# Latents loop of a one-core attention kernel: the normalised context signalled in thirds

## The chip, the cores and the metric

One core of a Trainium2 chip runs the whole program. The metric is device time in microseconds, the median of several runs, beside one profiled execution whose trace every reading is from. TensorE is called PE in the rows, its weight loads PEld, VectorE DVE, ScalarE ACT, GpSimd POOL and SyncE SP.

## The reference

Four layers of cross attention, each with a feed-forward part, work on x (32 batches of 56 rows, 128 wide) against a context (32 batches of 1500 rows, 128 wide). The change lies in the fourth attention, where the 56 rows of a batch are latents that attend to the layer-normalised context and to themselves:

```python
def _L3_xattn_ref(x, latents, mask, ...):
    x = layer_norm(x, ln_x_w, ln_x_b)                # the context, 1500 rows a batch
    latents = layer_norm(latents, ln_l_w, ln_l_b)    # 56 rows a batch
    q = latents @ Wq
    kv = jnp.concatenate([x, latents], axis=1) @ Wkv
    k, v = jnp.split(kv, 2, axis=-1)
    q, k, v = map(to_heads, (q, k, v))               # 8 heads of 64
    q = l2norm(q) * q_scale
    k = l2norm(k) * k_scale
    sim = jnp.where(full_mask, jnp.einsum('bhid,bhjd->bhij', q, k) * SCALE, max_neg)
    attn = jax.nn.softmax(sim, axis=-1)
    out = jnp.einsum('bhij,bhjd->bhid', attn, v)
    return layer_norm(out @ Wo, ln_o_w, ln_o_b)
```

## The kernel before

The loop over batches in `attention_latents` is written by hand, one instruction stream per engine, ordered by semaphores. A batch's context is 12 tiles of 125 rows (KT = 12, KP = 125) in three groups of four (NG = 3); the latents are a thirteenth tile (T = 13). Three buffers hold normalised contexts (`z`), two hold scores (`S`).

In one pass of the loop the engines work on three batches at once:

- TensorE first multiplies the turned context of batch b+1 with the key weights (`key_product`, three matmuls a tile, lines 2206 to 2208), and between these, for batch b, turns the running maxima (`turn_maxima`, line 2236) and spreads them. Then it forms the scores of batch b+1 (`score_product`, lines 2227 to 2229, thirteen products, the latents' first) and between them weighs the context of batch b by its exponentials (`weigh`, line 2260). After the eighth, ninth and tenth score product it turns one third each of the context of batch b+2 (`turn_context(b + 2, g)`, line 2186: four transposes into one PSUM bank).
- ScalarE squares the keys, takes a square root once a pass (`root`, line 2376), finishes the exponentials of batch b (line 2386), then normalises the twelve tiles of batch b+2 (`normalize`, line 2342) and after that takes each turned third out of PSUM (`take_context`, line 2354, then a rounded copy, line 2357).
- VectorE sums the squares, inverts the norms (line 2432 is its first step after the square root), scales the score tiles out of PSUM (`scale_scores`, line 2453) and keeps the running maxima: four pair maxima a pass (`raise_top`, line 2466).
- GpSimd adds the negated maxima to the 13 score tiles of batch b (line 2150), then forms the rest after rounding of each third of the context (`split_context`, line 2141, three subtractions a pass), one after each rounded copy.
- SyncE loads the rows of the next context (`load_rows`, line 1877) into the one buffer `raw` when the twelve normalisations have read it.

A product of scores waits until VectorE has scaled the product two places before it (two PSUM banks take turns). The third transposes of a batch wait for ScalarE's copy of the first third, as the two banks take turns there too; the first two wait for the squares of the batch before.

`z_made` is the semaphore of the change: `normalize` raises it, `turn_context` and SyncE wait for it.

Of the kernel before, what the change touches and what calls it, by code (L numbers as in the profile page):

```python
# [33 lines left out]
NG, HG = 2, 8  # L34
# [1808 lines left out]
def attention_latents(nc, s, a):  # L1843
# [5 lines left out]
    with ExitStack() as ctx:  # L1849
# [24 lines left out]
        def load_rows(sp, b):  # L1874
            keys = a["ctx_N"][b].rearrange("(p t) d -> p t d", t=KT)
            for r in (slice(0, 112), slice(112, KP)):
                sp.dma_start(raw[r, :, :], keys[r]).then_inc(loaded, 16)

        with ExitStack() as sub:
# [45 lines left out]
            with nc.Block() as block:  # L1925
                @block.gpsimd
                def _(pool):
                    for n, (whole, hi, lo) in enumerate(((wk, wk_hi, wk_lo), (latents, lat_hi, lat_lo))):
                        pool.wait_ge(rounded, n + 1)
                        nc.gpsimd.tensor_tensor(lo[:, :], whole[:, :], hi[:, :].bitcast(F32), ALU.subtract)\  # L1930
                            .then_inc(rests, 1)
# [141 lines left out]
        NG = KT // 4  # L2073
# [37 lines left out]
        def rows(t):  # L2111
            return KP if t < KT else SQ
# [9 lines left out]
        @block.sync  # L2122
        def _(sp):
            for b in range(1, B):
                sp.wait_ge(z_made, b)
                load_rows(sp, b)

        @block.gpsimd
# [46 lines left out]
        def _(pe):  # L2175
            def turn_context(b, g):

                if g == 0:
                    pe.wait_ge(z_made, b + 1)
                if g < 2:  # L2180
                    if b:
                        pe.wait_ge(squared, b * T)
                else:
                    pe.wait_ge(xn_full_made, b * NG + g - 1)
                for t in range(4):
                    mm = nc.tensor.transpose(s.ps[:, g % 2, t * KP:(t + 1) * KP], z[b % 3][:, 4 * g + t, 0:D],
                                             s.ident[0:KP, 0:KP])
                mm.then_inc(turned, 1)
# [108 lines left out]
            for g in range(NG):  # L2297
                turn_context(0, g)
            turn_latents(0)
            for b in range(-1, B):  # L2300
# [18 lines left out]
                for i in range(T):  # L2319
                    if b + 1 < B:  # L2320
                        score_product(b + 1, i)
                    later = [LEAD + (i + k) * (KT - LEAD) // T for k in range(2)]
                    if b >= 0 and later[1] > later[0]:
                        weigh(b, later[0])
                    if b + 2 < B and 7 <= i < 7 + NG:
                        turn_context(b + 2, i - 7)
                    elif b + 2 < B and i == 7 + NG:
                        turn_latents(b + 2)
# [6 lines left out]
        @block.scalar  # L2335
        def _(act):
            def normalize(b):
                act.wait_ge(loaded, b * 32 + 32)
                if b >= 3:
                    act.wait_ge(weighed, b - 2)  # L2340
                for t in range(KT):
                    ins = nc.scalar.activation(z[b % 3][:, t, 0:D], raw[:, t, :], ACT.Identity,
                                               bias=mean_rstd[:, b, t:t + 1], scale=rstd[:, b, t:t + 1])
                ins.then_inc(z_made, 1)

            def take_context(b):
                if b >= 2:
                    act.wait_ge(raw_made, (b - 1) * T)
                for g in range(NG):
                    cols = slice(g * 4 * KP, (g + 1) * 4 * KP)  # L2350
                    act.wait_ge(turned, b * NG + g + 1)
                    if b:
                        act.wait_ge(xn_lo_made, (b - 1) * NG + g + 1)
                    nc.scalar.activation(xn_full[:, cols], s.ps[:, g % 2, 0:4 * KP], ACT.Identity,
                                         bias=affine[:, 1:2], scale=affine[:, 0:1]).then_inc(xn_full_made, 1)
                    act.wait_ge(xn_full_made, b * NG + g + 1)
                    nc.scalar.activation(xn_hi[b % 2][:, cols], xn_full[:, cols], ACT.Copy).then_inc(xn_hi_made, 1)  # L2357

            def square(b, t):
                act.wait_ge(k_made, b * T + t + 1)  # L2360
                if b * T + t >= 4:
                    act.wait_ge(reduced, b * T + t - 3)
                nc.scalar.activation(squares[0:rows(t), (b * T + t) % 4, :], s.ps[0:rows(t), t % 2, 0:HID], ACT.Square)\  # L2363
                    .then_inc(squared, 1)

            def take_queries(b):
                act.wait_ge(G_made, b + 1)
                if b:
                    act.wait_ge(raw_made, b * T)
                nc.scalar.activation(G_hi[:, :], s.ps[:, 4, 0:HQ3], ACT.Copy).then_inc(G_taken, 1)  # L2370

            def root(b):
                act.wait_ge(reduced, b * T + T)
                if b:
                    act.wait_ge(S_made, b * T)
                nc.scalar.activation(inv_norms[:, :, :], norms[:, :, :], ACT.Sqrt).then_inc(root_made, 1)

            def take_shift(b):
                act.wait_ge(spread_made, b + 1)
                if b:  # L2380
                    act.wait_ge(shifted, b * T)
                nc.scalar.activation(shift[:, :], s.ps[0:KP, 5, 0:HQ3], ACT.Copy).then_inc(shift_made, 1)  # L2382

            def exp(b, t):
                act.wait_ge(shifted, b * T + t + 1)
                nc.scalar.activation(S[b % 2][0:rows(t), t, :], S[b % 2][0:rows(t), t, :], ACT.Exp).then_inc(exps_made, 1)  # L2386

            def take_latents_sum(b):
                act.wait_ge(lat_weighed, b + 1)
                if b:  # L2390
                    act.wait_ge(heads_made, b)
                nc.scalar.activation(mixed_lat[:, :], s.ps[:, 7, 0:HQ3], ACT.Copy).then_inc(lat_mixed, 1)

            EARLY = 6
            normalize(0)
            take_context(0)
            for b in range(-1, B):
                if b >= 1:
                    take_latents_sum(b - 1)
                for t in range(T):  # L2400
                    if b + 1 < B:
                        square(b + 1, t)
                    if t == 5 and b >= 0:
                        take_shift(b)
                    if t == 8 and b + 1 < B:
                        take_queries(b + 1)
                    if t >= T - EARLY and b >= 0:
                        exp(b, t - (T - EARLY))
                if b + 1 < B:
                    root(b + 1)  # L2410
                if b >= 0:
                    for t in range(EARLY, T):
                        exp(b, t)
                if b + 2 < B:
                    normalize(b + 2)
                if b + 2 < B:
                    take_context(b + 2)
            take_latents_sum(B - 1)
# [262 lines left out]
```

## Time and profile before

| | us |
|---|---|
| median of 3 runs | 3712.04 (3711.11 to 3712.06) |
| profiled execution | 3711.12 |
| its span, first to last instruction | 3709.4 |
| mean granted TensorE clock over the span | 0.950 |

Starts and durations are us from the span's start; a bracket at a row's end gives the idle time of that engine before the instruction and who ended it. A row with x4 merges four neighbours: its first number is the start of the first, its second their joint time. Matmuls are pipelined, so neighbouring rows of PE overlap.

### The profile page before, as it was taken

How to read it: one execution, taken by the hardware profiler on the slowest of the kernel's cores; microseconds unless marked ns; L12 is line 12 of the kernel's file. 1: busy time of each engine (PE TensorE's matmuls, PEld its weight loads, DVE VectorE, ACT ScalarE, POOL GpSimd, SP SyncE). 2: the span in 40 equal slices, each digit the busy share in tenths (PEclk: the TensorE clock that was granted, in tenths of full speed). 3: DMA queues.
4: the chain of work that ended last, by engine and by line, in shares of the span. 5: the costliest groups of instructions: out<-in, count | busy, mean ns of one | idle time of the engine just before them, and what ended most of it. 6: DMA issues, size and time to landing. Idle time of an engine off the chain costs nothing. (4 is left out here: it accounts for less than half of the span.)

```text
span 3709.4 us, 97007 instructions
## 1 busy us (share of the span) xinstructions
PE 3315.6 (89%) x40742; PEld 2436.6 (66%) x40742; DVE 2528.3 (68%) x3659; ACT 2094.5 (56%) x3894; POOL 1170.7 (32%) x1140
## 2 busy tenths in 40 slices
PE   8886999999999678999999995589999999999989
PEld 5664677777776565777777772356666666666654
DVE  4744677776774346777777755678888888888851
ACT  3521566565664124666656654367777777777733
POOL 0024212212211352222222110145655555565530
PEclk8977999999999788999999997799999999999989
DMA  6735566566562326455455420100000000000000
GB/s 186 225 93 146 160 163 167 152 162 165 146 170 54 98 94 146 120 138 126 118 139 122 122 62 6 32 17 26 18 26 26 18 26 17 26 17 26 18 10 18
DMA packets 134106, 333.75 MB, mean 90 GB/s; under 512 B 56259, under 2 KB 78347, under 8 KB 133675
## 3 DMA queue, kind: packets, MB, share of 16 engines
q1 hardware_dynamic: 130539, 321.11, 32.8%
q8 instruction: 323, 5.29, 0.6%
q0 software_dynamic: 3136, 6.46, 0.5%
q14 instruction: 108, 0.88, 0.1%
HBM read 162.39 MB, written 17.17 MB: 48 GB/s over the span
## 5 line engine op out<-in xcount | busy, mean ns | idle before, releaser
L2150 POOL TENSOR_TENSOR l_S<-l_S,l_shift 125x448 f32<-125x448 f32 (+1 forms) x416 | 461.3, 1146 | 283.4 <-ACT l_shift L2382 280.8
L1466 ACT ACTIVATE L1a_probs<-ps 125x448 f32<-125x448 f32 x768 | 383.5, 545 | 202.2 <-PE ps L1366 188.8
L1466 ACT ACTIVATE L2a_probs<-ps 125x448 f32<-125x448 f32 x768 | 383.0, 544 | 202.5 <-PE ps L1366 189.0
L1499 DVE TENSOR_REDUCE L2a_chunk_max<-ps 112x1 f32<-112x1000 f32 x256 | 301.0, 1196 | 148.3 <-PE ps L1325 147.9
L1499 DVE TENSOR_REDUCE L1a_chunk_max<-ps 112x1 f32<-112x1000 f32 x256 | 300.9, 1196 | 135.8 <-PE ps L1325 135.2
L2260 PE MATMUL ps<-l_S,l_z 125*128 125x448 f32 x768 | 343.6, 544 | 0.0
L2363 ACT ACTIVATE ctx_stats<-ps 125x512 f32<-125x512 f32 (+1 forms) x416 | 248.4, 597 | 152.8 <-PE ps L2208 143.1
L2427 DVE TENSOR_REDUCE l_norms<-ctx_stats 125x8 f32<-125x512 f32 (+1 forms) x416 | 268.4, 676 | 78.7 <-ACT ctx_stats L2363 78.6
L1270 POOL TENSOR_TENSOR L1a_k_lo<-L1a_k_full,L1a_k_hi 128x1000 fp32r<-128x1000 f32 x64 | 115.1, 1799 | 612.0 <-ACT L1a_k_hi L1423 609.5
L1325 PE MATMUL ps<-L1a_keys,L1a_queries 98*112 98x500 f32 x768 | 265.1, 428 | 47.0 <-DVE L1a_chunk_max L1499 20.5
L1325 PE MATMUL ps<-L2a_keys,L2a_queries 96*112 96x500 f32 x768 | 264.3, 427 | 47.7 <-DVE L2a_chunk_max L1499 20.5
L2453 DVE SCALAR_TENSOR_TENSOR l_S<-ps,l_neg_cols,l_inv_norms 125x448 f32<-125x448 f32 x384 | 255.7, 678 | 71.7 <-PE ps L2229 71.4
L1270 POOL TENSOR_TENSOR L2a_k_lo<-L2a_k_full,L2a_k_hi 128x1000 fp32r<-128x1000 f32 x64 | 114.8, 1794 | 600.3 <-ACT L2a_k_hi L1423 597.7
L1366 PE MATMUL ps<-L2a_queries,L2a_keys 98*125 98x224 f32 x1536 | 295.4, 294 | 5.6 <-DMA L2a_queries<-L2a_max_lo 5.2
L1366 PE MATMUL ps<-L1a_queries,L1a_keys 100*125 100x224 f32 x1536 | 295.9, 295 | 4.9 <-DMA L1a_queries<-L1a_max_lo 4.5
L1366 PEld LDWEIGHTS ps<-L1a_queries,L1a_keys 100*125 100x125 f32 x1536 | 243.6, 188 | 66.3 <-issue 13.4
L1366 PEld LDWEIGHTS ps<-L2a_queries,L2a_keys 98*125 98x125 f32 x1536 | 242.8, 187 | 67.2 <-issue 13.5
L2141 POOL TENSOR_TENSOR l_xn_lo<-xn,l_xn_hi 128x500 fp32r<-128x500 f32 x96 | 163.4, 1714 | 243.7 <-ACT l_xn_hi L2357 243.6
L2386 ACT ACTIVATE l_S<-l_S 125x448 f32<-125x448 f32 (+1 forms) x416 | 222.4, 571 | 8.6 <-POOL l_S L2150 8.2
L2227 PE MATMUL ps<-l_G_hi,l_xn_hi 128*125 128x448 f32 x384 | 198.4, 517 | 6.9 <-DVE l_S L2455 4.0
L2206 PE MATMUL ps<-l_wk_hi,l_xn_hi 128*125 128x512 f32 x384 | 181.0, 471 | 7.6 <-DVE l_lat_N L2497 2.5
L1382 PE MATMUL ps<-L1a_probs,L1a_v 125*9 125x56 f32 x12288 | 176.7, 213 | 1.1 <-issue 1.1
(495 smaller groups left out, 7087.1 us busy)
## 6 DMA issues: line engine op xcount, KB each, us to landing
L1a_keys<-L1a_k_hi SPq DMA_DIRECT2D x256, 187.5 KB
L2a_keys<-L2a_k_hi SPq DMA_DIRECT2D x256, 187.5 KB
L1a_ctx_T<-in_ctx_T SPq DMA_DIRECT2D x32, 750.0 KB, 6.2
xn<-L_valid SPq DMA_DIRECT2D x32, 750.0 KB, 7.6
L1a_keys<-L1a_k_lo SPq DMA_DIRECT2D x128, 187.5 KB
L2a_ctx_T<-in_ctx_T SPq DMA_DIRECT2D x32, 750.0 KB, 6.5
L2a_keys<-L2a_k_lo SPq DMA_DIRECT2D x128, 187.5 KB
a_ctx_N<-in_ctx_N SPq DMA_DIRECT2D x32, 672.0 KB
```

Of the source, the lines that this page charges most:

```text
L1270: nc.gpsimd.tensor_tensor(k_lo[:, cols], k_full[:, cols], k_hi[:, cols].bitcast(F32), ALU.subtract)\
L1325: mm = nc.tensor.matmul(s.ps[0:RW, bank(item) + half, 0:KC], queries[b % NQ][0:SHIFT, r // 2, r % 2 * RW:(r % 2 + 1) * RW], keys[b % NKB][ ...
L1366: mm = nc.tensor.matmul(s.ps[0:KP, i % 3, g % 2 * GC4:(g % 2 + 1) * GC4], keys[b % NKB][:, g, t * KP:(t + 1) * KP], queries[b % NQ][:, g, ...
L1466: nc.scalar.activation(probs[t % NPR][:, h * HQ // 2:(h + 1) * HQ // 2], s.ps[0:KP, i % 3, 0:HQ // 2], ACT.Exp).then_inc(probs_made, 1)
L1499: ins = nc.vector.tensor_reduce(chunk_max[:, n, 0:1], product, AX.XY, ALU.max)
L2150: nc.gpsimd.tensor_tensor(S[b % 2][0:r, t, :], S[b % 2][0:r, t, :], shift[0:r, :], ALU.add)\
L2227: nc.tensor.matmul(out, tile_of(b, t, 0), G_hi[:, :], start=True, stop=False)
L2260: mm = nc.tensor.matmul(s.ps[:, 6, 0:HQ3], z[b % 3][:, t, 1:D + 1], S[b % 2][:, t, :], start=(t == 0), stop=(t == KT - 1))
L2363: nc.scalar.activation(squares[0:rows(t), (b * T + t) % 4, :], s.ps[0:rows(t), t % 2, 0:HID], ACT.Square)\
L2386: nc.scalar.activation(S[b % 2][0:rows(t), t, :], S[b % 2][0:rows(t), t, :], ACT.Exp).then_inc(exps_made, 1)
L2427: nc.vector.tensor_reduce(norms[0:r, t, :], squares[0:r, (b * T + t) % 4, :].rearrange("p (h d) -> p h d", h=H8), AX.X, ALU.add).then_inc( ...
L2453: ins = nc.vector.scalar_tensor_tensor(*heads_of, neg_cols[:, b, t:t + 1], factors, ALU.add, ALU.mult)
```

## The change

`normalize` raises `z_made` after every fourth of its twelve activations, three times a batch where it was once. Each group of transposes waits for its own third: the first (g = 0) for the fourth activation, the second for the eighth, the third for the twelfth. SyncE's reload waits for the same point as before, the twelfth, which is now count 3b. No instruction is added to or taken from an engine's work, and the order on each engine is the same.

```diff
         @block.sync
         def _(sp):
             for b in range(1, B):
-                sp.wait_ge(z_made, b)
+                sp.wait_ge(z_made, b * NG)
                 load_rows(sp, b)
...
             def turn_context(b, g):
 
-                if g == 0:
-                    pe.wait_ge(z_made, b + 1)
+                pe.wait_ge(z_made, b * NG + g + 1)
                 if g < 2:
                     if b:
                         pe.wait_ge(squared, b * T)
...
                 for t in range(KT):
                     ins = nc.scalar.activation(z[b % 3][:, t, 0:D], raw[:, t, :], ACT.Identity,
                                                bias=mean_rstd[:, b, t:t + 1], scale=rstd[:, b, t:t + 1])
-                ins.then_inc(z_made, 1)
+                    if t % 4 == 3:
+                        ins.then_inc(z_made, 1)
```

## Rows read from the trace of the kernel before

**Rows 1.** Page, busy time of each engine over the whole span:

```profile
PE 3315.6 (89%) x40742; PEld 2436.6 (66%) x40742; DVE 2528.3 (68%) x3659; ACT 2094.5 (56%) x3894; POOL 1170.7 (32%) x1140
```

**Rows 2.** Stretches: length, busy time (instructions) by engine, granted clock, DMA:

```profile
2473.00:2476.00 3.00, 3.00 (x9) 2.03 (x8) 1.77 (x2) 1.46 (x3) 1.81 (x1) 0.50 0.81 234
...
2500.00:2536.00 36.00, 35.07 (x180) 23.43 (x179) 29.48 (x44) 26.75 (x51) 20.32 (x19) 1.00 0.08 22
```

**Rows 3.** Waits, 2450 to 3520 us: total us, times, longest:

```profile
PE ps L2186 <- ACT l_z L2342: 18.7, 29, 2.0
...
PEld ps L2186 <- ACT l_z L2342: 29.8, 29, 2.3
```

**Rows 4.** Timeline of ScalarE, an ordinary pass: start, us, instruction:

```profile
3113.39 0.29 ACT L2376 ACTIVATE l_inv_norms<-l_norms 125x104 f32<-125x104 f32 x1
...
3118.37 4.72 ACT L2342 ACTIVATE l_z<-l_ctx_N,l_mean_rstd,l_rstd 125x128 f32<-125x128 f32 x12
...
3149.42 0.29 ACT L2376 ACTIVATE l_inv_norms<-l_norms 125x104 f32<-125x104 f32 x1
```

**Rows 5.** Timeline of TensorE, the same pass:

```profile
3122.16 0.37 PE L2229 MATMUL ps<-l_G_hi,l_xn_lo 128*125 128x448 f32 x1
3123.15 0.65 PE L2186 MATMUL ps<-ident,l_z 125*128 125x125 f32 x4 [0.62 <-ACT l_z L2342]
```

**Rows 6.** Timeline of VectorE, the same pass:

```profile
3123.23 0.68 DVE L2453 SCALAR_TENSOR_TENSOR l_S<-ps,l_neg_cols,l_inv_norms 125x448 f32<-125x448 f32 x1
...
3125.17 1.09 DVE L2466 TENSOR_TENSOR l_top<-l_top,l_S 125x896 f32<-125x896 f32 x1
...
3128.04 0.68 DVE L2453 SCALAR_TENSOR_TENSOR l_S<-ps,l_neg_cols,l_inv_norms 125x448 f32<-125x448 f32 x1 [1.12 <-PE ps L2229]
```

**Rows 7.** Timeline of all engines, the pass with the long step on line 2432:

```profile
2968.01 0.29 ACT L2376 ACTIVATE l_inv_norms<-l_norms 125x104 f32<-125x104 f32 x1
...
2968.33 3.03 DVE L2432 TENSOR_SCALAR l_inv_norms<-l_inv_norms 125x104 f32<-125x104 f32 x1 [1.39 <-ACT l_inv_norms L2376]
...
2978.76 0.36 PE L2229 MATMUL ps<-l_G_hi,l_xn_lo 128*125 128x448 f32 x1
...
2978.96 0.59 PE L2186 MATMUL ps<-ident,l_z 125*128 125x125 f32 x4
...
2979.64 0.77 ACT L2354 ACTIVATE xn<-ps,l_affine 128x500 f32<-128x500 f32 x1 [1.92 <-PE ps L2229]
...
2979.83 0.68 DVE L2453 SCALAR_TENSOR_TENSOR l_S<-ps,l_neg_cols,l_inv_norms 125x448 f32<-125x448 f32 x1
...
2981.21 1.25 POOL L2141 TENSOR_TENSOR l_xn_lo<-xn,l_xn_hi 128x500 fp32r<-128x500 f32 x1 [7.86 <-ACT l_xn_hi L2357]
...
2981.66 1.75 DVE L2466 TENSOR_TENSOR l_top<-l_top,l_S 125x896 f32<-125x896 f32 x1
...
2984.63 1.09 DVE L2466 TENSOR_TENSOR l_top<-l_top,l_S 125x896 f32<-125x896 f32 x1
2984.69 2.16 POOL L2141 TENSOR_TENSOR l_xn_lo<-xn,l_xn_hi 128x500 fp32r<-128x500 f32 x1 [0.16 <-ACT l_xn_hi L2357]
...
3005.30 0.29 ACT L2376 ACTIVATE l_inv_norms<-l_norms 125x104 f32<-125x104 f32 x1
```

**Rows 8.** Timeline, the pass with the longest wait of line 2186:

```profile
2469.57 0.37 PE L2229 MATMUL ps<-l_G_hi,l_xn_lo 128*125 128x448 f32 x1
...
2471.89 0.65 PE L2186 MATMUL ps<-ident,l_z 125*128 125x125 f32 x4 [1.95 <-ACT l_z L2342]
...
2499.78 0.29 ACT L2376 ACTIVATE l_inv_norms<-l_norms 125x104 f32<-125x104 f32 x1
```

**Rows 9.** Timeline of ScalarE where the loop starts:

```profile
2407.96 0.77 ACT L2354 ACTIVATE xn<-ps,l_affine 128x500 f32<-128x500 f32 x1 [1.25 <-PE ps L2186]
```

**Rows 10.** Timeline of VectorE, the loop's first scores, the fourth pair maximum:

```profile
2439.75 2.06 DVE L2466 TENSOR_TENSOR l_top<-l_top,l_S 125x896 f32<-125x896 f32 x1
```

**Rows 11.** Line 2432: ns min/median/max, first and last start:

```profile
L2432 DVE TENSOR_SCALAR l_inv_norms<-l_inv_norms x32: 215/774/3026, 2426.0 to 3545.9; 125x104 f32<-125x104 f32 x32
```

## Prediction

> **What bounds the kernel now.** The page's busy shares come first [rows 1]. TensorE has 89% of the span, but that is a mean over unlike stages, and the change touches one: the loop over 32 batches that begins near 2402 us. So the next view is a stretch of that loop [rows 2]: in 36 us TensorE is busy 35.07, VectorE 29.48, ScalarE 26.75, at a granted clock of 1.00. TensorE is the engine to feed, and it stands for about 1 us per pass. The view of waits between 2450 and 3520 us says on what [rows 3]: TensorE's longest wait for another engine is that of the transposes on line 2186 for the normalised context of line 2342, 18.7 us in 29 waits as the matmul rows count it and 29.8 us as the weight loads do.
>
> One ordinary pass shows the place. A pass is counted here from one square root of ScalarE (line 2376) to the next, 3113.39 to 3149.42, 36.03 us [rows 4]. ScalarE starts the twelve normalisations at 3118.37 and is done after 4.72 us, at 3123.09; SyncE and TensorE are told only then. TensorE began the last matmul of the eighth score product at 3122.16 and its transposes at 3123.15, 0.06 us after ScalarE's end [rows 5]. So the wait ends on ScalarE's last normalisation, though the four transposes read only the first four tiles.
>
> Whether the rest follows is read from VectorE [rows 6]. After the transposes it works through maxima and the ninth and tenth score tiles, and then stands 1.12 us for TensorE before the tile at 3128.04. TensorE thus leads there; VectorE could take work that comes up to 1.12 us earlier.
>
> **A pass without the wait.** The trace of before holds one, and the forecast leans on it. From 2968.01 to 3005.30 VectorE's step on line 2432, 0.77 us at the median, took 3.03 us, so that the score products came 2 us late and the context was already normalised [rows 7]. There the transposes follow the start of the matmul before them by 0.20 us (2978.76, 2978.96); in the ordinary pass it is 0.99. Call the start of the transposes T. From T to the next square root the exceptional pass takes 26.34 us (2978.96 to 3005.30), the ordinary one 26.27 (3123.15 to 3149.42). VectorE also stands alike: its seventh full score tile starts at 2979.83, T+0.87 [rows 7], and at 3123.23 in the ordinary pass [rows 6], which is T+0.87 too if T comes 0.79 earlier, at 3122.36. So this pass is the changed pass from T on, but for its late start.
>
> **The change part by part.** *The signals.* ScalarE's twelve activations stay; two more of them signal. No row shows what a signal costs by itself. The twelve stand 4.72 / 12 = 0.39 us apart with one signal among them [rows 4]; a cost of a tenth of that for each new one is 0.08 us a pass, on an engine whose copy follows at T+0.7 (below). Taken as nothing, at most 28 x 0.08 = 2 us.
>
> *When a third is ready.* At 0.39 us apart the thirds are ready near 3119.9, 3121.5 and at 3123.09. TensorE would want the first at 3122.36 and the others after a score product more each, so later than the twelfth is there or close to it: between the first and the third transposes lie two score products of three matmuls and two pairs of weighings. None waits for its third. What is queued behind them (score products nine to eleven, weighings) is no longer held.
>
> *The added waits.* The second and third transposes of a pass get a wait that they had not. The first group already carries two, and where both were met it began 0.20 us after its predecessor [rows 7]. So nothing; were each 0.05 us, 3 us in all.
>
> *ScalarE after it.* Its copy of the first third still follows all twelve normalisations. It starts 0.68 us after T in the exceptional pass (2979.64) [rows 7]; in the ordinary one the normalisations end at 3123.09 = T+0.73 [rows 4], so it comes at once behind them and moves with T.
>
> *VectorE and GpSimd, what is late next.* GpSimd's first subtraction (line 2141) then starts at T+2.25 and VectorE's third pair maximum (line 2466) at T+2.7 to 2.8, so that they overlap. In the ordinary pass the maximum, at 3125.17, takes 1.09 [rows 6]. In the exceptional pass the subtraction starts first, at 2981.21, and the maximum takes 1.75 [rows 7]. That 0.66 us eats more than half of VectorE's 1.12, and it is why I take 26.34 for the rest and not 26.27.
>
> *SyncE's* reload waits for the same twelfth activation (count 3b for b): not moved.
>
> *The sum.* The matmuls' 18.7 us less the longest wait, 2.0, are 16.7 in 28 passes, 0.60 each [rows 3]; the ordinary pass has 0.62 there [rows 5] and a start that is 0.99 - 0.20 = 0.79 late, so the mean late start is 0.77. Less 0.07 (26.34 - 26.27): 0.70 a pass, which makes a pass 35.33; 28 x 0.70 = **19.6 us**.
>
> One pass, which ends at 2499.78, waited longer [rows 8]: its transposes began at 2471.89 and not at 2469.57 + 0.20 = 2469.77, 2.12 late, and behind that idle the granted clock was 0.50, 1.2 GHz, from 2473 to 2476 [rows 2]. With T at 2469.77 and 26.34 after it the pass ends at 2496.11: 3.7 us. Without a gain in the clock, 2.12 - 0.07 = 2.05. I take **3.7**, as the stretch at 0.50 follows the idle that goes.
>
> At the loop's start the first copy waits 1.25 us for transposes that can now be done by then [rows 9]. At most 1.25; nothing, if what follows is held by another engine. I take **1.0**, nearer to the row.
>
> 19.6 + 3.7 + 1.0 = 24.3 us. The profiled execution took 3711.1 us (span 3709.4): 3686.8; it stood 0.9 under the median of 3712.0, so **3687.7**. Own range: 0.77 a pass, 3.7, 1.25, and 2.0 if the odd step on line 2432 stays away give 28.5, 3683.5; 2.05 for the third pass, nothing at the start, and two such steps more at 37.30 - 35.33 = 2.0 each give 17.7, 3694.3.
>
> **Rivals.**
> *1. The fourth maximum falls behind the third subtraction.* In the exceptional pass VectorE's next pair maximum started at 2984.63 and GpSimd's last subtraction at 2984.69: 0.06 us decided, and GpSimd's then took 2.16 us [rows 7]. The other order is in the loop's first pass, where that maximum took 2.06 us [rows 10]: 0.97 more, on VectorE, which has then used up its 1.12. A pass is then at most 35.33 + 0.97 = 36.30, 0.28 over now: 28 x 0.28 = 7.8 lost, 3.7 - 0.97 and 1.0 still won, +4, **3716**. For it: the 0.06. Against it: in the pass with the same places the maximum was first. It decides if ScalarE's first copy, and with it the maximum, comes 0.06 later against T. With half the passes it makes 3701.
> The Trainium skill (SBUF — State Buffer, section SBUF: two separate sides) says that the port pair shared by VectorE and GpSimd is an exclusive lock, held for the whole instruction by whichever starts first. By that rule the third maximum would begin at T+3.50 and end at T+4.59, 0.14 us after the row's T+4.45, the fourth come after the third subtraction, and the time be rival 1's. The row agrees that one is held up, and differs by the 0.14.
>
> *2. The long step on line 2432 becomes the rule (slower).* It took 3.03 us once and 0.77 at the median of 32 [rows 11], beside GpSimd's subtractions of the maxima. A pass with it took 37.30 (2968.01 to 3005.30) [rows 7]: 28 x 1.27 = 35.6 lost, 3.7 + 1.0 won, +31, **3743**. The gain is used up at 24.3 / 2.0 = 12 such passes. Against it: it came once in 32, and both its place and the subtractions' are set by the key products before them, which move together.
>
> *3. The wait only moves.* If key products or ScalarE ended the pass anyway, 3712. Against it: 26.34 beside 26.27.
>
> **How the numbers follow.** Forecast 0.62; rival 1 in most passes 0.14, in part of them 0.11; rival 2 0.05; rival 3 0.08. A measurement of this kernel can tell about 0.2%, 7.4 us. Faster: 0.62 + 0.11, 0.73. Same: rival 3, and rival 1 at +4, 0.21. Slower: rival 2 and a worse rival 1, 0.06. The range takes the forecast's, the part cases and no gain: 3682 to 3712.
>
> **What would show it.** The transposes' wait on line 2342 gone but for the loop's start; square roots 35.3 us apart; GpSimd's first subtraction starting before a third maximum of 1.75 us; no clock of 0.50 near 2473. Wrong: square roots 36 us apart or more with the wait gone (then the fourth maximum at 2.06, or line 2432 at 3.03, says which).

## The result, and the profile after

On one chip, in six runs each, the changed kernel took 3686.84 us at the median (3675.22 to 3695.85) and the kernel before 3712.05 (3706.35 to 3721.92). The comparison's ratio is 0.9919, with a 95% interval of [0.9902, 0.9937]; on the 3712.04 us of before that is 3681.97 us, some 30 faster, where 24.3 had been forecast; the two medians by themselves are 25.2 apart. On a second chip (below) the ratio was 0.9934 [0.9915, 0.9954], which is 3687.5 us. Faster, by about the amount forecast or a little more: the first value lies 0.03 us below the low end of the range (3682), the second on the forecast.

The profiled execution of the changed kernel took 3675.22 us and happened to be the fastest of its six, 11.6 under their median. Its span is 3673.5 us, 35.9 shorter than that of before, and that number must be taken apart before it is compared with 24.3. Busy time on the page, which answers to [rows 1]:

```profile
PE 3306.6 (90%) x40742; PEld 2435.6 (66%) x40742; DVE 2544.0 (69%) x3659; ACT 2091.4 (57%) x3894; POOL 1166.1 (32%) x1140
```

VectorE does the same 3659 instructions and is busy 15.7 us longer: some of them, the third maximum below for one, now last longer beside a subtraction of GpSimd. Three stretches of the span follow, for the kernel before and the changed one: up to the first normalisation of the loop, from there to the last square root (the loop), and what is left. The columns are length, then busy time (instructions) of PE, PEld, DVE, ACT and POOL, granted clock, DMA share and GB/s. Before:

```profile
0.00:2402.00 2402.00, 2073.17 (x34678) 1618.87 (x34678) 1556.05 (x2206) 1199.45 (x2233) 520.95 (x561) 0.93 0.49 128
2402.00:3545.60 1143.60, 1097.26 (x5541) 734.31 (x5542) 923.95 (x1375) 842.07 (x1575) 631.09 (x564) 0.99 0.08 22
3545.60:3709.40 163.80, 145.22 (x525) 83.46 (x523) 48.34 (x78) 52.98 (x88) 18.67 (x17) 0.90 0.05 16
```

After:

```profile
0.00:2393.30 2393.30, 2070.39 (x34678) 1616.96 (x34678) 1557.04 (x2206) 1198.38 (x2233) 520.37 (x561) 0.93 0.49 128
2393.30:3513.60 1120.30, 1095.27 (x5541) 737.31 (x5542) 938.59 (x1375) 840.16 (x1575) 627.08 (x564) 0.99 0.08 22
3513.60:3673.50 159.90, 140.97 (x525) 81.29 (x523) 48.33 (x78) 52.91 (x88) 18.66 (x17) 0.93 0.05 16
```

The loop, where the edit is, gives 1143.60 - 1120.30 = 23.3 us. The other 12.6 (8.7 ahead of it, 3.9 behind) lie where the instructions are the same in number; in the last stretch the granted clock was 0.93 and not 0.90.

Inside the loop the forecast's signs are there. TensorE's longest waits for other engines between 2440 and 3490 us (total us, times, longest) no longer name the normalised context; the 18.7 us of [rows 3] are gone, with no row for it on TensorE at all:

```profile
PE ps L2226 <- DVE l_S L2453: 5.4, 28, 0.2
PE ps L2226 <- DVE l_S L2455: 3.4, 2, 1.7
PE ps L2205 <- ACT ctx_stats L2363: 1.2, 2, 0.8
```

Two stretches of 36 us, to be held against [rows 2], the first where the longest wait was, the second of the pass below:

```profile
2450.00:2486.00 36.00, 35.46 (x181) 23.47 (x180) 29.12 (x44) 27.54 (x53) 21.56 (x21) 1.00 0.08 22
```

```profile
3086.00:3122.00 36.00, 35.73 (x182) 23.92 (x182) 30.43 (x45) 27.39 (x53) 20.93 (x20) 1.00 0.08 23
```

TensorE is busy 35.73 of 36 us, where it was 35.07, and the first stretch has a clock of 1.00 throughout: the dip to 0.50 went with the idle before it. An ordinary pass on ScalarE (start, us, instruction), which answers to [rows 4]:

```profile
3089.82 0.29 ACT L2376 ACTIVATE l_inv_norms<-l_norms 125x104 f32<-125x104 f32 x1
...
3094.82 4.72 ACT L2341 ACTIVATE l_z<-l_ctx_N,l_mean_rstd,l_rstd 125x128 f32<-125x128 f32 x12
...
3125.12 0.29 ACT L2376 ACTIVATE l_inv_norms<-l_norms 125x104 f32<-125x104 f32 x1
```

The pass takes 35.30 us. The twelve activations with three signals take 4.72 us, as with one. The same pass on all engines, to be read against [rows 5 to 7]:

```profile
3098.59 0.37 PE L2228 MATMUL ps<-l_G_hi,l_xn_lo 128*125 128x448 f32 x1
3098.79 0.59 PE L2185 MATMUL ps<-ident,l_z 125*128 125x125 f32 x4
...
3099.47 0.77 ACT L2354 ACTIVATE xn<-ps,l_affine 128x500 f32<-128x500 f32 x1
3099.66 0.68 DVE L2453 SCALAR_TENSOR_TENSOR l_S<-ps,l_neg_cols,l_inv_norms 125x448 f32<-125x448 f32 x1
...
3101.03 1.26 POOL L2141 TENSOR_TENSOR l_xn_lo<-xn,l_xn_hi 128x500 fp32r<-128x500 f32 x1 [5.87 <-ACT l_xn_hi L2357]
...
3101.49 1.75 DVE L2466 TENSOR_TENSOR l_top<-l_top,l_S 125x896 f32<-125x896 f32 x1
...
3104.46 1.09 DVE L2466 TENSOR_TENSOR l_top<-l_top,l_S 125x896 f32<-125x896 f32 x1
3104.51 2.17 POOL L2141 TENSOR_TENSOR l_xn_lo<-xn,l_xn_hi 128x500 fp32r<-128x500 f32 x1 [0.16 <-ACT l_xn_hi L2357]
```

T is 3098.79, 0.20 behind the start of the matmul before it. The copy starts at T+0.68, VectorE's score tile at T+0.87, the third maximum takes 1.75, and the fourth, at T+5.67, is 0.05 ahead of GpSimd's last subtraction. This is the exceptional pass of [rows 7] to a few hundredths of a microsecond, and from T to the square root it takes 26.33 us against 26.34 there.

The pass that had the longest wait [rows 8], on ScalarE and TensorE:

```profile
2450.78 0.29 ACT L2376 ACTIVATE l_inv_norms<-l_norms 125x104 f32<-125x104 f32 x1
...
2459.03 0.59 PE L2185 MATMUL ps<-ident,l_z 125*128 125x125 f32 x4
...
2485.64 0.29 ACT L2376 ACTIVATE l_inv_norms<-l_norms 125x104 f32<-125x104 f32 x1
```

It takes 34.86 us. The first copy of the loop, which had waited 1.25 us [rows 9], waits no longer:

```profile
2397.92 0.75 ACT L2354 ACTIVATE xn<-ps,l_affine 128x500 f32<-128x500 f32 x1
```

Line 2432, as in [rows 11] (ns, min/median/max): its longest is of the same size, and two of the loop's passes, of 37.25 and 37.29 us, hold one near 3 us, where before had one.

```profile
L2432 DVE TENSOR_SCALAR l_inv_norms<-l_inv_norms x32: 215/790/3033, 2416.5 to 3513.9; 125x104 f32<-125x104 f32 x32
```

### The profile page after: what moved, and what is told of

Same layout as the page of the kernel before. It is cut to its first block and busy times, and to the rows that moved or that the text cites. A ratio compares the mean times of both kernels' runs of the same rounds, so it can differ in the third digit from the quotient of the medians.

```text
span 3673.5 us, 97070 instructions
## 1 busy us (share of the span) xinstructions
PE 3306.6 (90%) x40742; PEld 2435.6 (66%) x40742; DVE 2544.0 (69%) x3659; ACT 2091.4 (57%) x3894; POOL 1166.1 (32%) x1140
## 5 line engine op out<-in xcount | busy, mean ns | idle before, releaser
L2453 DVE SCALAR_TENSOR_TENSOR l_S<-ps,l_neg_cols,l_inv_norms 125x448 f32<-125x448 f32 x384 | 252.2, 675 | 36.3 <-PE ps L2228 36.3
```

Of the source, the lines that this page charges most:

```text
L2453: ins = nc.vector.scalar_tensor_tensor(*heads_of, neg_cols[:, b, t:t + 1], factors, ALU.add, ALU.mult)
```

## The experiments

The theory: in each pass TensorE starts its transposes 0.7 to 0.8 us earlier, nothing behind them moves against T, and so the loop is some 24 us shorter, while what differs outside it is not the edit's. The rivals are these: the edit also gains outside the loop; the last of the added signals and waits matter; the margin of 0.05 us on VectorE decides (rival 1); the long step on line 2432 comes oftener (rival 2).

All runs in one table, from the traces (us). "Pass" is the median from one square root to the next; "long" counts the passes with a step of about 3 us on line 2432; "outside" is the span less the loop. "Before" and "after" ran on one chip, e1 to e4 on a second, e5 to e8 on a third.

| kernel | loop | outside | pass | square root to T | T to square root | long |
|---|---|---|---|---|---|---|
| before | 1143.6 | 2565.8 | 36.02 | 9.76 | 26.27 | 1 |
| e1, before again | 1144.6 | 2563.8 | 36.01 | 9.75 | 26.26 | 2 |
| after | 1120.3 | 2553.2 | 35.31 | 8.99 | 26.32 | 2 |
| e2, after again | 1117.9 | 2575.7 | 35.33 | 8.99 | 26.34 | 0 |
| e3, first wait for eleven | 1144.1 | 2560.9 | 35.68 | 9.40 | 26.26 | 9 |
| e4, first wait alone early | 1122.0 | 2561.5 | 35.30 | 8.98 | 26.30 | 3 |
| e5, after without line 2432 | 1116.0 | 2570.3 | 35.31 | 8.98 | 26.30 | 0 |
| e6, pause ahead of the copy | 1124.9 | 2564.1 | 35.35 | 8.98 | 26.36 | 1 |
| e7, e3 without line 2432 | 1129.6 | 2571.3 | 35.71 | 9.37 | 26.34 | 0 |
| e8, before without line 2432 | 1142.0 | 2566.0 | 36.00 | 9.77 | 26.23 | 0 |

**e1, the kernel before, and e2, the changed kernel, traced once more on another chip.** No edit.

> The kernel before, unchanged, for a second trace. Theory (the change is worth 0.70 us a pass, some 23 us, and all of it inside the latents loop; the 12 us more in the profiled execution of the change lie outside the loop and belong to the execution, not to the change): ordinary passes of 36.02 us again, the loop from its first normalisation to its last square root 1141 to 1148 us (1143.6 in the first trace), while the times before and after the loop differ from the first trace of before by several us, in the layer norms and expert parts, with no edit at all. Rival (the change also moves the stages around the loop): before the loop 2402.0 and after it 163.8 us as in the first trace, to within 1 us.

> The changed kernel, unchanged, timed against the kernel before in more rounds, and a second trace. Theory: ordinary passes of 35.31 us, the loop 1119 to 1125 us by the number of long steps on line 2432 (2.0 us each; 1120.3 with two), start of the loop anywhere from 2390 to 2405 us; the median of the times 22 to 28 us under the kernel before. Rival (the stages before the loop gain with the change): loop start near 2393 again and the times 33 to 38 us under.

e1 took 3710.12 us in its one run, 17 below the median of the same kernel on that chip (3727.22, below), so the time of a single run is not held against a median below; loops and passes are. e1 repeats the loop of before to 1.0 us and its pass to 0.01, but its loop begins 5.1 us earlier and its last stretch is 3.1 longer, with no edit at all.

e2 was timed at 3699.44 us (3693.61 to 3708.66, six runs) beside 3727.22 for before on that chip (3716.40 to 3737.25, eleven runs): 0.9934 [0.9915, 0.9954]. Its three stretches:

```profile
0.00:2407.30 2407.30, 2078.45 (x34678) 1623.10 (x34678) 1556.54 (x2206) 1199.63 (x2232) 520.37 (x561) 0.93 0.49 127
2407.30:3525.20 1117.90, 1096.06 (x5541) 737.49 (x5542) 934.22 (x1375) 840.69 (x1575) 626.91 (x564) 0.99 0.08 22
3525.20:3693.60 168.40, 148.20 (x525) 85.57 (x523) 48.40 (x78) 52.94 (x88) 18.62 (x17) 0.89 0.05 15
```

The loop is again short, 1117.9, and somewhat below what was expected, as no long step came. The stretch ahead of it, though, is 14.0 us longer than in the first trace of the same kernel (2407.3, where 2390 to 2405 was expected), and the one behind it 8.5 longer at a clock of 0.89 where that had 0.93. So the 12.6 us outside the loop lie within what two traces of one kernel differ by, and nothing shows that they are the edit's: over the table the means outside are 2565.2 for the three kernels with the old wait (before, e1, e8) and 2565.3 for the seven others.

**e3, the first third waits for eleven activations.** Every activation signals, and the first transposes wait for the eleventh, the others for the twelfth. SyncE's reload, not shown in the cut, waits for the twelfth as before (count 12 b).

```
-                    if t % 4 == 3:
-                        ins.then_inc(z_made, 1)
+                    ins.then_inc(z_made, 1)
...
-                pe.wait_ge(z_made, b * NG + g + 1)
+                pe.wait_ge(z_made, b * KT + (11 if g == 0 else KT))
```

> The change, but every normalisation signals, and the first transposes wait for the eleventh of them, the other two groups for the twelfth. Theory (the wait ends on whichever activation it names; the transposes want to start 0.73 us before the twelfth ends): the eleventh ends 0.39 us before the twelfth, so the transposes start 0.34 to 0.40 us later than in the change and a pass takes 35.65 to 35.72 us. Rival (any signal before the twelfth frees the chain, as the gain comes from the order of GpSimd's and VectorE's steps): 35.31.

3706.76 us in one run. The median pass is 35.68, in the middle of what was expected, but the loop is as long as before. Nine passes of 37.2 to 37.3 us gave the gain back (a tenth long step lies behind the loop's last square root), and the line's own row shows the step that makes them; under it one such pass, on ScalarE, VectorE and GpSimd:

```profile
L2431 DVE TENSOR_SCALAR l_inv_norms<-l_inv_norms x32: 214/810/3023, 2421.3 to 3541.9; 125x104 f32<-125x104 f32 x32
```

```profile
2705.08 7.84 POOL L2150 TENSOR_TENSOR l_S<-l_S,l_shift 125x448 f32<-125x448 f32 x7
...
2708.48 0.29 ACT L2375 ACTIVATE l_inv_norms<-l_norms 125x104 f32<-125x104 f32 x1
...
2708.80 2.98 DVE L2431 TENSOR_SCALAR l_inv_norms<-l_inv_norms 125x104 f32<-125x104 f32 x1 [1.39 <-ACT l_inv_norms L2375]
...
2745.73 0.29 ACT L2375 ACTIVATE l_inv_norms<-l_norms 125x104 f32<-125x104 f32 x1
```

The pass takes 37.25 us, 1.6 over the median. Nine of them make 14 us. That is rival 2, in another kernel than the one it was feared for, and seen in one trace.

**e4, only the first wait is early.** As e3, but the first transposes wait for four activations and both others for all twelve.

```
-                pe.wait_ge(z_made, b * NG + g + 1)
+                pe.wait_ge(z_made, b * KT + (4 if g == 0 else KT))
```

> The change, but every normalisation signals (twelve signals a batch where the change has three), the first transposes wait for the fourth, and the other two groups both for the twelfth. Theory (signals cost nothing, and only the first group's wait was ever late): passes of 35.31 us, the twelve normalisations 4.72 us. Rival (a signal costs time, or the second and third group gain from waits of their own): normalisations longer than 4.75 us or passes over 35.36.

3685.18 us in one run, a pass of 35.30 and a loop of 1122.0, with three long steps. So signals of their own for the second and third transposes are worth nothing that shows. The twelve activations with twelve signals, on ScalarE:

```profile
3102.99 4.71 ACT L2341 ACTIVATE l_z<-l_ctx_N,l_mean_rstd,l_rstd 125x128 f32<-125x128 f32 x12
```

4.71 us, against 4.72 with one: the signals cost nothing that shows.

**e5, the change without line 2432.** A floor added in the square root takes the place of the maximum.

```
-  nc.scalar.activation(inv_norms[:, :, :], norms[:, :, :], ACT.Sqrt).then_inc(root_made, 1)
+  nc.scalar.activation(inv_norms[:, :, :], norms[:, :, :], ACT.Sqrt, bias=floor[:, 0:1]).then_inc(root_made, 1)
...
-  nc.vector.tensor_scalar(inv_norms[:, :, :], inv_norms[:, :, :], L2_EPS, None, ALU.max).then_inc(inv_made, 1)
-  dve.wait_ge(inv_made, b * 2 + 1)
```

> The change, with VectorE's step on line 2432 (the maximum of the norms and 1e-12) taken out; in its place the square root of ScalarE adds 1e-24 to the squared norm, so a norm is floored in another way than the reference's. Theory (that step, beside GpSimd's subtractions, is what makes a pass 37.3 us now and then): no pass over 35.8 us among the last 29, the ordinary pass 35.1 to 35.3 (VectorE starts its first score tile 0.8 us earlier, but TensorE had nearly nothing to wait for there), the loop 1111 to 1117 us, the time some 28 to 34 us under the kernel before. Rival (the long step is not that line's own but any step of VectorE at that place): the reciprocal behind it takes over 2 us in some passes, and the pass lengths look as before.

3685.83 us (3681.99 to 3695.34, six runs) beside 3719.74 for before on its chip: 0.9910 [0.9895, 0.9925]. What is left of the place on VectorE, and the square root on ScalarE, over the whole run (ns, min/median/max):

```profile
L2433 DVE RECIPROCAL l_inv_norms<-l_inv_norms x32: 802/803/806, 2425.3 to 3518.5; 125x104 f32<-125x104 f32 x32
```

```profile
L2377 ACT ACTIVATE l_inv_norms<-l_norms,l_floor x32: 381/381/384, 2424.9 to 3518.1; 125x104 f32<-125x104 f32 x32
```

The reciprocal behind the same square roots never stretches, no pass is long, and the loop is the shortest of all, 1116.0. The ordinary pass stays at 35.31: a step of 0.8 us less on VectorE gains nothing there, as VectorE is ahead of TensorE; what goes is 2 us for each long step. Whether this version beats the change is not shown by the times, whose ratios overlap. Its loop is the shortest of the table, but against e2, which had no long step either, it is 1.9 us, and 1.5 of these lie in the first pass (34.40 against 35.89 us), which after and e4 have short as well (34.62 and 34.60).

**e6, a pause ahead of the first copy.** A small activation delays ScalarE's copy against T, to try the 0.06 us of rival 1.

```
+                nc.scalar.activation(pause[:, :], rstd[:, 0:1, :].rearrange("p b t -> p (b t)"), ACT.Copy)
```

> The change, with one more small activation (12 columns, into a tile of its own) between the twelve normalisations and ScalarE's copy of the first third, so that the copy comes some 0.2 us later against the transposes. Theory (the fourth pair maximum and GpSimd's third subtraction stand 0.05 us apart, and the copy moves only the first of them): the subtraction now comes first, the fourth maximum takes about 2.06 us, and a pass 36.1 to 36.3 us. Rival (the order there does not matter, VectorE's delay is taken up by its idle time): a pass of 35.3 to 35.5 us.

3690.78 us in one run. The pause moved the copy to between T+0.63 and T+0.79, so that both outcomes are in one trace. The fourth maximum lost to the subtraction in the five passes, of those after the first, in which the copy came at T+0.77 or later, and won at T+0.74 and earlier. One that lost, on all engines:

```profile
2756.07 0.59 PE L2186 MATMUL ps<-ident,l_z 125*128 125x125 f32 x4
2756.75 0.20 ACT L2350 ACTIVATE l_pause<-l_rstd 125x12 f32<-125x12 f32 x1
2756.85 0.74 ACT L2356 ACTIVATE xn<-ps,l_affine 128x500 f32<-128x500 f32 x1
...
2760.00 3.04 POOL L2142 TENSOR_TENSOR l_xn_lo<-xn,l_xn_hi 128x500 fp32r<-128x500 f32 x2 [0.35 <-ACT l_xn_hi L2359]
...
2761.82 2.17 DVE L2468 TENSOR_TENSOR l_top<-l_top,l_S 125x896 f32<-125x896 f32 x1
```

One that won. Here the maximum keeps its 1.09 us and GpSimd's last subtraction is held up (its last two take 3.98 us together, where the pass above has 3.04):

```profile
2720.78 0.59 PE L2186 MATMUL ps<-ident,l_z 125*128 125x125 f32 x4
2721.40 0.20 ACT L2350 ACTIVATE l_pause<-l_rstd 125x12 f32<-125x12 f32 x1
2721.51 0.75 ACT L2356 ACTIVATE xn<-ps,l_affine 128x500 f32<-128x500 f32 x1
...
2724.70 3.98 POOL L2142 TENSOR_TENSOR l_xn_lo<-xn,l_xn_hi 128x500 fp32r<-128x500 f32 x2 [0.39 <-ACT l_xn_hi L2359]
...
2726.48 1.09 DVE L2468 TENSOR_TENSOR l_top<-l_top,l_S 125x896 f32<-125x896 f32 x1
```

The first copy is at T+0.78, the second at T+0.73. So a few hundredths decide, as rival 1 said. But the passes that lost take 35.96 to 35.99 us, below the 36.1 to 36.3 expected: losing costs about 0.65 and not 0.97. (e6's one long step fell into the second pass, which took 39.38 us where the change has 34.86; TensorE stood 3.14 us there, and the granted clock was 0.50, 1.2 GHz, for 3.4 us behind that.)

**e7, e3 without line 2432, and e8, before without it.** e7 has the edits of e3 and e5, e8 that of e5 on the kernel before.

> The kernel that waits for the eleventh normalisation, with the step on line 2432 taken out as in the kernel without the maximum (norms floored in another way). Theory (its ten long steps, 1.6 us each, are what gave its gain back, and its later start is worth no more than 0.37 us a pass): no pass over 36.3 us after the third, ordinary passes of 35.5 to 35.7 us, the loop 1122 to 1130 us. Rival (something else than line 2432 makes every second or third pass long when the transposes wait for ScalarE): passes of 37.2 us remain.

> The kernel before, with the step on line 2432 taken out as in the kernel without the maximum (norms floored in another way). Theory (in the kernel before ScalarE's twelfth normalisation sets the pass, and VectorE's earlier start at the scores moves nothing): ordinary passes of 36.0 us as in the kernel before, none of 37.3, the loop 1141 to 1143 us. Rival (the 0.8 us on VectorE is on the path whatever the context does): passes of 35.3 us, the change's gain by another way.

e7 took 3702.61 us and e8 3709.70, one run each. e7's reciprocal stays at 802 to 805 ns, no pass is long, and the loop falls from e3's 1144.1 to 1129.6:

```profile
2402.70:3532.30 1129.60, 1097.81 (x5541) 733.70 (x5542) 910.84 (x1345) 842.34 (x1574) 632.42 (x564) 0.99 0.08 22
```

That is near what e3's nine passes had cost (1144.1 - 9 x 1.6 = 1129.7). The agreement to 0.1 is luck: 1.4 of the 14.5 us lie in the first pass (35.90 us in e3, 34.50 in e7), for the reason given in the next section, and 13.2 in the passes behind the second. Still, the long steps are nearly the whole of what hid e3's gain. e8's loop, 1142.0, is 1.6 to 2.6 under the two of before, which had one and two long steps.

## Why the prediction was right, and where it was wrong

**What bounds the loop: right.** TensorE waited for ScalarE's last normalisation though it needed the fourth. e4 shows that this wait alone makes the gain, and e3 that a wait for the eleventh gains its share: T comes 0.36 us earlier, near the 0.39 between two activations.

**The pass from T on: right.** 26.30 to 26.36 us at the median in every kernel with the early wait, against the 26.34 taken from the exceptional pass; the third maximum grows to 1.75 us as forecast, and a pass is 35.31 where 35.33 was forecast.

**The sum: its three terms near their sizes, two more not named.** The 23.3 us of the first pair of loops are made of 28 passes x 0.71 = 19.8 (19.6 forecast), the pass with the long wait 38.22 - 34.86 = 3.4 (3.7: its T came 2.08 earlier, and the rest took 26.61 and not 26.34, as ScalarE's normalisations ended later against T there and its first copy came at T+1.95), the loop's start 0.8 (1.0), 1.25 in the first pass, which no term named, and a long step more, -2.0. The mean of after, e2 and e4 is 1120.1, that of before and e1 1144.1: 24.0 us, where 24.3 was forecast. The three named terms make 24.0 too; that the two others nearly cancel is luck. The pass with the long wait is there in e1 and e8 too (38.25 and 38.23 us), with its stretch at 0.50; after, e2, e4 and e5 have 34.85 to 34.89 and no such stretch.

The 1.25 us go with the granted clock. In all ten traces TensorE waits some 2.5 us for VectorE near the same place of the first pass. Behind that wait the clock was 0.50 (1.2 GHz) for 3.4 us in before, e1, e2, e3 and e8, whose first passes take 35.68 to 35.90 us, and stayed at 1.00 in after, e4, e5, e6 and e7, where they take 34.40 to 34.64. The stretch in before, after and e2, in each some 20 us behind the first square root:

```profile
2446.00:2449.00 3.00, 3.00 (x8) 2.24 (x7) 2.97 (x5) 1.16 (x2) 0.00 (x0) 0.50 0.01 3
```

```profile
2436.50:2439.50 3.00, 2.90 (x12) 1.83 (x11) 2.96 (x6) 1.79 (x3) 0.00 (x0) 1.00 0.01 3
```

```profile
2449.60:2452.60 3.00, 3.00 (x10) 2.26 (x9) 2.74 (x5) 0.81 (x2) 0.00 (x0) 0.50 0.01 3
```

As after and e2 are the same kernel, the 1.25 us cannot be counted as the edit's.

**The signals and waits at nothing: right.** 4.71 us with twelve signals, and e4 with the early first wait alone gives the same pass.

**Where it was wrong: the range's low end.** The step that failed is "own range". It put the largest value of each loop term on the time of before and gave 3683.5, and the range began at 3682; the first comparison came out 0.03 us below that. The step takes some 2566 us outside the loop as fixed, that is, it puts their spread at nothing without a reason. The spread is not nothing: the traces hold 2553.2 to 2575.7 us there, 22.5 apart, where the edit touches nothing, and the same kernel before ran from 3706.35 to 3721.92 us. The comparison of six runs each has an interval of 13 us ([0.9902, 0.9937] of 3712), and its centre came out 5.7 us below the forecast, with no term of the loop to account for it; on the second chip it came out at the forecast. Whether any of the 5.7 belongs to the change stays open, but the traces show nothing for it: their means outside the loop agree to 0.1 us, closer than values so scattered can be trusted to. The term that was missing is the comparison's own spread, some 6.5 us to either side, which the text knew (0.2%, 7.4 us) and did not put into the range; with it the low end would have been near 3677.

**Rival 1: the mechanism is real, its price was too high.** The forecast charged the whole 0.97 us of a lost maximum. But of VectorE's 1.12 us of idle [rows 6] the third maximum eats 0.66, so 0.46 is left, and the lost maximum's 2.16 - 1.09 = 1.07 should cost 1.07 - 0.46 = 0.61; e6 measures about 0.65. By e6's lost passes, all 28 lost would have made 28 x (36.02 - 35.97), a gain of 1.4 us and not a loss of 7.8. In the change itself no pass after the first lost: the margin of 0.05 us held in every one.
The rule of the Trainium skill (SBUF — State Buffer, section SBUF: two separate sides), a lock held by whichever of the two engines starts first, agrees with the passes of e6, where the one that started first ran at its own length and the other was held up, and nearly in size. By it the third maximum would end 1.09 us after the subtraction's end at 3102.29 and the lost one in e6 1.09 after 2763.04; the rows have 0.95 both times (3103.24 and 2763.99). With the rule's 0.14 us more the fourth maximum would have lost in the change too; measured, it won.

**Rival 2: the price was right, the reason against it was not.** A long step costs 37.27 - 35.31 = 2.0 us, as said. The step's place and the subtractions' did move together as well: behind the loop's second pass the step starts 0.39 to 0.45 us into a subtraction each time, in every trace. What failed is the conclusion that it stays rare: in e3, whose transposes start 0.4 us later than in the change, 9 passes of 31 held the long step, against none to three in the others. That is one trace, and why e3 differs stays open.

**Rival 3: fell.** The wait was not moved.

## What to carry to other kernels

Where a trace holds one pass that by accident lacks the wait, read the changed pass off it from that point on: it gave 26.34 us for a measured 26.32. Range and chances then need the spread of everything the edit does not touch, which here was as large as the gain. And a step that shares its time with a row of another engine's short instructions can take several times as long now and then (0.79 and 3.03 us here), and how often it does can change with an edit of tenths of a microsecond elsewhere, so a small edit near it needs a trace that counts how often it does.

## What was not expected of the hardware

VectorE's step on line 2432 (0.21 us where nothing runs beside it) meets a row of GpSimd subtractions that follow one another, 1.12 us each (8.97 / 8). Four rows of the changed kernel, GpSimd and VectorE, the first two of a long step, the others of an ordinary one:

```profile
2659.58 8.97 POOL L2150 TENSOR_TENSOR l_S<-l_S,l_shift 125x448 f32<-125x448 f32 x8
...
2664.38 3.03 DVE L2432 TENSOR_SCALAR l_inv_norms<-l_inv_norms 125x104 f32<-125x104 f32 x1 [1.39 <-ACT l_inv_norms L2376]
```

```profile
2623.17 10.10 POOL L2150 TENSOR_TENSOR l_S<-l_S,l_shift 125x448 f32<-125x448 f32 x9
...
2629.11 0.79 DVE L2432 TENSOR_SCALAR l_inv_norms<-l_inv_norms 125x104 f32<-125x104 f32 x1 [1.39 <-ACT l_inv_norms L2376]
```

Counted on from the row's start, the ordinary step ends with the subtraction that it meets (2623.17 + 6 x 1.122 = 2629.90, the step's end), the long one with the second after it (2659.58 + 7 x 1.121 = 2667.43, the step ends at 2667.41): 0.79 + 2 x 1.12 = 3.03. So two subtractions that had not begun when the step did went ahead of it. The step in e3 shows the same (2705.08 + 6 x 1.12 = 2711.80, its end 2711.78). The longest of all, 3.57 us in e6's second pass, ended with the third after it. In e5, e7 and e8 the reciprocal, put in the same place beside the same subtractions, took 802 to 806 ns each time and never stretched. What decides between the two outcomes stays open: long and short steps came at offsets against the running subtraction that differ by some hundredths of a microsecond or not at all.

The clock outside the loop is the other thing: the last stretch ran at 0.90, 0.93 and 0.89 in before, after and e2, 163.8, 159.9 and 168.4 us long, with the same 525 matmuls. Why one execution gets more of it than another no run here shows.
